# Copying the attention accumulator behind the second instead of the fourth exponential of the next block

**Profiler page.** One profiled execution on the slowest core, in us unless ns is written; L12 is line 12 of the kernel. 1 busy time (PEld: TensorE's weight loads), 2 busy tenths in 40 slices (PEclk: granted clock), 3 DMA queues, 4 the chain that ended last, 5 costly groups with the idle time before them and its releaser, 6 DMA issues.

```text
span 1066.0 us, 20836 instructions
## 1 busy us (share of the span) xinstructions
PE 991.1 (93%) x6383; PEld 425.6 (40%) x6383; DVE 869.7 (82%) x2145; ACT 744.5 (70%) x1595; POOL 454.1 (43%) x1134
## 2 busy tenths in 40 slices
PE   8789999999999999999999999999999999999970
PEld 4112222222222222222222222222224999999970
DVE  4888888988998999999999999999944766776656
ACT  5057777777777777777777777777788555555534
POOL 8423332443343344443433444434344666643334
PEclk9679999999999999999999999999999999999995
DMA  6713362243226232222222332222032444454435
GB/s 189 186 54 79 79 180 64 65 89 104 56 54 154 58 74 71 63 60 55 54 55 63 71 70 64 59 55 55 22 84 93 158 159 157 157 178 157 157 96 228
DMA packets 63408, 104.59 MB, mean 98 GB/s; under 512 B 14926, under 2 KB 36046, under 8 KB 60990
## 3 DMA queue, kind: packets, MB, share of 16 engines
q1 hardware_dynamic: 56996, 92.88, 32.0%
q0 software_dynamic: 4720, 9.99, 2.9%
q10 hardware_dynamic: 1584, 0.41, 0.2%
HBM read 60.87 MB, written 18.37 MB: 74 GB/s over the span
## 4 chain that ended last, share of the span: by engine, by line
PE 78%; DVE 5%; SPq 4%; issue 4%; ACT 3%; POOL 3%; DMA 2%; ACTq 0%; POOLq 0%
PE score_ps L476 24%; PE acc L485 24%; PE block_ps L460 14%; PE score_ps L624 6%; PE block_ps L634 2%; PE acc L634 2%; PE block_ps L624 2%; ACT spare L710 2%; PE misc L493 1%; DVE probs L1067 1%; ACT probs L751 1%; DMA k_mem<-wb 1%; DVE stats L1108 1%; DVE block_max L835 1%; POOL k_mem L1153 1%
## 5 line engine op out<-in xcount | busy, mean ns | idle before, releaser
L835 DVE TENSOR_REDUCE block_max<-block_ps 128x1 f32<-128x512 f32 x1024 | 657.2, 682 | 72.5 <-PE block_ps L463 65.8
L751 ACT ACTIVATE probs<-score_ps 128x512 f32<-128x512 f32 x1024 | 565.7, 600 | 138.5 <-PE score_ps L476 127.6
L485 PE MATMUL acc<-probs,v_grp 128*9 128x512 f32 x2048 | 268.6, 596 | 12.5 <-ACT spare L710 11.4
L463 PE MATMUL block_ps<-pair_k,pair_q 64*128 64x512 bf16 x496 | 193.6, 390 | 0.0
L476 PE MATMUL score_ps<-q_mem,spare 75*128 75x512 bf16 x512 | 169.3, 385 | 4.6 <-issue 3.0
L476 PE MATMUL score_ps<-q_mem,k_mem 75*128 75x512 bf16 x512 | 171.7, 388 | 1.4 <-DMA q_mem<-max_rows_s 1.1
L476 PEld LDWEIGHTS score_ps<-q_mem,spare 75*128 75x128 bf16 x512 | 44.9, 99 | 165.0 <-ACT probs L751 132.1
L476 PEld LDWEIGHTS score_ps<-q_mem,k_mem 75*128 75x128 bf16 x512 | 45.7, 99 | 162.0 <-ACT probs L751 126.4
L1365 POOL DMA_INDIRECT y_disp<-pair_k,dest_s x71 | 69.5, 979 | 93.9 <-DVE pair_k L1080 86.7
L460 PE MATMUL block_ps<-spare,q_mem 64*128 64x512 bf16 x256 | 99.0, 387 | 2.3 <-DVE block_max L835 1.7
L624 PE MATMUL score_ps<-pair_k,k_mem 128*128 128x128 f32 x760 | 98.2, 278 | 3.1 <-issue 3.0
(11 more groups left out here) (184 smaller groups left out, 1177.1 us busy)
## 6 DMA issues: line engine op xcount, KB each, us to landing
k_mem<-wb SPq DMA_DIRECT2D x48, 324.0 KB
q_mem<-q_dram SPq DMA_DIRECT2D x32, 192.0 KB
k_mem<-k_dram SPq DMA_DIRECT2D x32, 192.0 KB
spare<-k_dram SPq DMA_DIRECT2D x32, 192.0 KB
pair_k<-k_dram SPq DMA_DIRECT2D x62, 96.0 KB
x_s<-x_disp SPq DMA_DIRECT2D x71, 65.0 KB
spare<-y_disp SPq DMA_DIRECT2D x8, 512.0 KB, 6.7
q_mem<-wb SPq DMA_DIRECT2D x12, 324.0 KB
```

The lines of the kernel that those rows point to most:

```text
L463: nc.tensor.matmul(block_ps[:, (at + 1) % RING, :], pair_q[LOW:P, u % 2, h * HALF + q:h * HALF + q + P], pair_k[LOW:P, u % 2, h, n * HALF: ...
L485: ins = nc.tensor.matmul(acc[32 * h:32 * h + VW, :], v_grp[slot][:, kt, h, :], probs[:, kt % 2, h, :], start=(kt == 0), stop=(kt == KT - 1 ...
L751: nc.scalar.activation(probs[:, kt % 2, h, :], score_ps[:, (n * GH + h) % RING, :], ACT.Exp, scale=SCALE).then_inc(s["exp_done"], 1)
L835: nc.vector.tensor_reduce(block_max[:, odd, i % 2, i // 2:i // 2 + 1], block_ps[:, (u * MAX_BLOCKS + at) % RING, :], AX.X, ALU.max).then_i ...
```

**Timings so far.**

- median of 3 runs: 1070.55 us (1068.04 to 1071.77)
- profiled execution, its time: 1067.6 us
- profiled execution, its span: 1066.0 us
- granted TensorE clock, mean: 0.972
- PE busy: 991.1 us (93%)
- DVE busy: 869.7 us (82%)
- ACT busy: 744.5 us (70%)
- POOL busy: 454.1 us (43%)
- chain that ended last, PE's share: 78%

**Task.**

```python
q = split_heads(_tlin(x, w_q, s_q, b_q))
k = split_heads(_tlin(x, w_k, s_k, b_k))
v = split_heads(_tlin(x, w_v, s_v, b_v))
scores = jnp.einsum('bhqd,bhkd->bhqk', q, k) / jnp.sqrt(jnp.float32(HEAD))
attn = jax.nn.softmax(scores, axis=-1)
ctx = jnp.einsum('bhqk,bhkd->bhqd', attn, v)
ctx = ctx.transpose(0, 2, 1, 3).reshape(B, S, H)
return _tlin(ctx, w_o, s_o, b_o)
```

**Modification.** The copy of `acc` stays in the first key step of a block (`kt == 0`), but moves from behind the loop over the four heads into it, behind the exponential of head 1. What it waits for (`pv_done` of the last `weigh` of the block before) and what it raises (`ctx_ready`) are as they were. The copy of the very last block is elsewhere and unchanged.

```diff
@@ -750,8 +750,8 @@
                                 act.wait_ge(s["pv_done"], n - 1)
                             nc.scalar.activation(probs[:, kt % 2, h, :], score_ps[:, (n * GH + h) % RING, :],
                                                  ACT.Exp, scale=SCALE).then_inc(s["exp_done"], 1)
-                        if kt == 0 and not (opening and uu == 0):
-                            keep_context(m - (uu == 0), (uu - 1) % 4)
+                            if (kt, h) == (0, 1) and not (opening and uu == 0):
+                                keep_context(m - (uu == 0), (uu - 1) % 4)
```

**Forecast.** The prediction took PE to set the pace in attention, in step with ACT and DVE through two rings of three banks. Saving 31 times 0.37, or 11.5 us, off 1070.5 gave 1059 us, range 1056 to 1064.5.

**After the run.** Change in run time: -0.7%.

With the copy behind the second exponential the kernel takes 1062.35 us (median of 20 executions, 1056.93 to 1072.51), against 1070.1 us before (20 executions, 1066.03 to 1075.86). The ratio is 0.993 with a 95% interval of 0.9913 to 0.9946: faster by 5.8 to 9.3 us, 7.75 by the medians.

The account below looks back on a forecast made before the run.

Parts of the forecast that it names:

- The wait for the copy is on the path and is removed: At each of 31 attention block changes PE stands still for the accumulator copy, 0.37 us each, 11.4 us in all.
- The copy can't start before the old weighing ends, about 1.1 us after its start: At the block change the moved copy still waits for the old weighing, running from about 420.37 to 420.95.
- The third exponential is 0.16 us late, the fourth by under 0.1, and both remaining bounds of the new weighing: At the block change, exponentials and maximum matmuls both put the first weighing near 422.08; gain 0.36 to 0.42 us a block.
- DVE can follow, perhaps with some of the gain taken back: In the rest of the block DVE, idle about 2 us a block for PE's pairs, can be fed 0.4 us sooner.
- 31 times 0.37, 11.5 us: Summed over the attention block changes, the saving was put at 11.5 us off 1070.5.
- The way to a slower end, the score ring slipping behind an ACT that waits in order: Third exponential late, every block loses 0.2 us net, 6 us in all, about 1077 us; slower given chance 0.04.

**Why the prediction was right, and where its size was off.**

The main cause of the measured outcome is the step from one block of attention to the next. The weighing (L485) is the matmuls that add up the values into the accumulator, the pair (L460, L463) makes scores from which DVE takes maxima, and the copy (L710) empties the accumulator. Before the change PE waited 11.4 us in all, 31 times, for the copy of the accumulator; now it waits for it never, and the step from the old block's last weighing to the new one's first takes 2.89 us instead of 3.22. That is 0.33 us in each of 31 steps, about 10 us. The kernel became 7.75 us faster (1070.1 to 1062.35 us).

- *The wait for the copy is on the path and is removed.* Right. PE's idle time before the weighing fell from 12.5 to 1.3 us, and moving the copy one exponential further on or back changed the kernel's time, with 1064.8 us and 1072.05 us against 1068.8 us before on the chip on which these two ran.
- *The copy can't start before the old weighing ends, about 1.1 us after its start.* Right: 1.11 us. With the copy one exponential earlier it started at 1.12 us, no sooner, and ACT idled 0.81 us ahead of it. ACT took the exponentials behind the waiting copy only after it. The Trainium skill's page "TensorE: Matmul & The Clock Gate", section "Architectural detail: the array is 16× 32×32, not 1× 128×128", says that ACT's queue is strictly first in, first out. The trace agrees: the 0.81 us of idling came ahead of the copy, with an exponential ready behind it.
- *The third exponential is 0.16 us late, the fourth by under 0.1, and both remaining bounds of the new weighing, the exponentials and the pair held by DVE, come about 2.81 us after the old weighing's start.* This step missed a bound, and so mis-sized the gain: 0.36 to 0.42 us a block was said, 0.33 was measured. The score matmul of the next key step needs the bank that the third exponential frees. It stands ahead of the pair, and it moved from 2.05 to 2.25 us after the old weighing's start; the pair behind it moved from 2.47 to 2.57 us, and the weighing with it. The lateness of the third exponential was in the sum (0.16 us; it was 0.18), and the fourth was late by under 0.1 as said; the way of the third to PE through the ring of three banks was left out. With the copy behind the third exponential, which then is on time, the pair was back at 2.48 us.
- *DVE can follow, perhaps with some of the gain taken back.* DVE followed: in undisturbed blocks the whole 0.33 us of the step is found in the block (23.56 to 23.23 us).
- *31 times 0.37, 11.5 us.* About 1.4 us of the difference to the measured 7.75 is the missed bound (the step and the block shrank by 0.32 to 0.33 us, and 31 times 0.325 is 10.1). Of the other 2.4 us the likeliest seat is the stretch of eight blocks in which two 2 MB weight loads run. There PE stood still for 1.3 to 2.0 us at a time, with and without the change, where the program waits for rows of later blocks; with the copy behind the first or the third exponential it was 0.4 to 1.1 us at the same two loads. In two profiles of the change these blocks took 193.3 and 194.4 us, against 192.3 before, where eight times 0.325 us less was due, and behind three of the four standstills PE's clock fell to 1.2 GHz. With the loads cut into 256 KB pieces they took 187.2 and 188.4 us with the change and 189.7 without, and the kernel 1058 us with the change and 1066.6 without, 8.6 us apart by the medians. The sum took the step between blocks for all of the kernel's time and left out the stretches in which a transfer sets the pace. That this seat explains all of the 2.4 us isn't shown, nor why these blocks lost more with the change (7.5 and 8.6 us over eight undisturbed ones) than with the copy at any of the three other places (1.7 to 3.8 us): these are single profiles, and the intervals of the times are as wide as the 2.4 us.
- *The way to a slower end, the score ring slipping behind an ACT that waits in order.* It didn't happen at this position, beyond the 0.10 us at the pair. It does happen one exponential earlier, where the step took 3.39 us and the kernel 1072.05 us, 3.2 us slower than before.

**What to carry to other kernels.**

A copy that must wait for the end of a matmul belongs at the point of an in-order engine's program at which that matmul is just done: later, and the next user of the buffer waits; earlier, and everything behind it waits. Here one exponential further on made the step 0.24 us longer than at the best of the four places (3.13 against 2.89 us) and one earlier 0.50 us longer (3.39); the first of the two kernels gained 4.0 us over the old place, the second lost 3.2, where the best one gained 7.75 and, in a second measurement, 6.9. When a wait on an engine is moved, follow every item behind it to what it frees (here a bank of a ring of three), for the next bound is often there and not at the wait that was removed. And add up blocks, not spans: a single profile whose span hadn't changed at all (1066.2 against 1066.0 us) held the whole mechanism, 0.33 us a block, under a slow start and two falls of the clock.

**What the runs showed of the hardware.**

PE's clock fell to 1.2 GHz behind some standstills of 1 to 2 us and not behind others. In the kernel before it didn't fall behind 1.28 and 1.76 us; with the change it fell behind 1.25, 1.83 and 2.02 us, and not behind 1.51 us. So in these runs the length of a standstill alone didn't decide it. In each of these standstills the DMA engines were full (busy share 1.00 to 1.03), and PE had been busy in all of the 4 us before it. Behind shorter standstills, of 0.6 to 1.1 us, the clock held in every profile. A fall that lasted over 6 us went with a block of 28.40 us where 23.23 is the rule; 2.02 us of the 5.17 were the standstill itself. The Trainium skill's page "TensorE: Matmul & The Clock Gate", section "What's actually happening", states that low speed is the default and that activity releases it, and that the time of the switch to full speed varies by 0.5 us either way from run to run. The trace agrees that the time varies: in two executions whose code is the same up to there, before and after the change, the granted clock was 1.00 and 0.50 from 65 to 70 us of the span. PE had been busy for 8.0 and 7.0 us of the 10 us ahead of that, so the two cases are not quite alike. Apart from that, the same kernel, in the same place, once held its clock behind a standstill (1.51 us) and once didn't (1.25 us).

The time of an execution goes in the main with its granted clock: of the 20 executions of the change the fastest, 1056.93 us, had 0.972 and the slowest, 1072.51 us, had 0.961.
